# Turning the normalised tokens of the next batch on TensorE instead of by DMA, with three changes of order, in a spectral attention and MLP kernel

**Profiler page.** One profiled execution on the slowest core, in us unless ns is written; L12 is line 12 of the kernel. 1 busy time (PEld: TensorE's weight loads), 2 busy tenths in 40 slices (PEclk: granted clock), 3 DMA queues, 4 the chain that ended last, 5 costly groups with the idle time before them and its releaser, 6 DMA issues.

```text
span 2662.6 us, 33849 instructions; the slowest of 8 cores (2656.7 to 2662.6 us)
## 1 busy us (share of the span) xinstructions
PE 2578.4 (97%) x13120; PEld 1222.7 (46%) x13120; DVE 982.0 (37%) x1464; ACT 567.2 (21%) x652; POOL 220.1 (8%) x419
## 2 busy tenths in 40 slices
PE   2999899999999999999999999999999999999999
PEld 1545344444454444444455444444445544444443
DVE  7572212462246322254235531236324633121112
ACT  5333210230042410032015231013103432101100
POOL 5003000110000200021000110012000020000000
PEclk9999999999999999999999999999999999999999
DMA  9986933674462663375464394247358149222212
GB/s 228 159 139 150 183 113 107 172 201 106 122 149 79 163 143 106 112 205 160 118 140 103 107 183 125 95 143 215 112 133 170 54 107 204 94 107 79 72 65 101
DMA packets 157690, 354.42 MB, mean 133 GB/s; under 512 B 63514, under 2 KB 63642, under 8 KB 156638
## 3 DMA queue, kind: packets, MB, share of 16 engines
q1 hardware_dynamic: 113918, 216.97, 28.1%
q0 software_dynamic: 27488, 89.15, 20.3%
q10 hardware_dynamic: 16128, 46.14, 4.4%
HBM read 347.24 MB, written 75.77 MB: 159 GB/s over the span
## 4 chain that ended last, share of the span: by engine, by line
PE 88%; DVE 6%; DMA 2%; issue 1%; ACT 1%; POOL 1%; DVEq 0%; ACTq 0%; SPq 0%; POOLq 0%
PE pw L516 44%; PE pw L527 25%; PE pw L460 4%; PE pw L697 3%; PE pw L448 3%; PE pw L501 2%; DVE idx_u L851 2%; DVE rN L852 2%; DVE max L850 1%; PE pw L452 1%; DMA oc_s<-rF 1%; PE pw L570 1%; DMA rH<-x 1%; PE pw L555 1%; DVE rH L843 1%
## 5 line engine op out<-in xcount | busy, mean ns | idle before, releaser
L516 PE MATMUL pw<-xnT,rS 128*128 128x512 bf16 x6144 | 1335.4, 379 | 13.5 <-DVE rH L843 5.9
L516 PEld LDWEIGHTS pw<-xnT,rS 128*128 128x128 bf16 x6144 | 598.9, 98 | 738.0 <-issue 22.8
L527 PE MATMUL pw<-rW,rH 128*128 128x512 bf16 x3072 | 674.1, 379 | 0.0
L843 DVE TENSOR_TENSOR rH<-pw,rH 128x1024 bf16<-128x1024 f32 x192 | 234.9, 1223 | 730.2 <-PE pw L516 666.3
L527 PEld LDWEIGHTS pw<-rW,rH 128*128 128x128 bf16 x3072 | 296.2, 98 | 361.8 <-issue 12.7
L1069 ACT ACTIVATE rH<-pw 128x1024 bf16<-128x1024 f32 x192 | 196.6, 1024 | 1231.9 <-PE pw L516 1195.3
L975 DVE SCALAR_TENSOR_TENSOR rN<-pw,rN 128x1024 f32<-128x1024 f32 x64 | 78.3, 1224 | 533.2 <-PE pw L531 533.2
L460 PE MATMUL pw<-rH,rW 128*128 128x512 bf16 x512 | 115.6, 379 | 0.0
L448 PE MATMUL pw<-rH,rW 128*128 128x342 bf16 x512 | 113.2, 308 | 0.1
L697 PE MATMUL pw<-rF 128*128 128x512 bf16 x512 | 111.2, 379 | 0.0
L1032 ACT CAST rH<-pw 128x768 bf16<-128x768 f32 x32 | 25.3, 800 | 333.2 <-DVE rN L980 275.5
(11 more groups left out here) (177 smaller groups left out, 1534.1 us busy)
## 6 DMA issues: line engine op xcount, KB each, us to landing
rS<-gu_s SPq DMA_DIRECT2D x192, 512.0 KB, 4.7
rN<-x SPq DMA_DIRECT2D x112, 512.0 KB, 4.3
out<-rN ACTq DMA_DIRECT2D x64, 512.0 KB, 2.7
rW<-Wqkv POOLq DMA_DIRECT2D x32, 768.0 KB, 26.1
rW<-wd POOLq DMA_DIRECT2D x24, 1024.0 KB, 35.0
gu_s<-gu POOLq DMA_DIRECT2D x24, 512.0 KB, 11.9
xn_s<-rN ACTq DMA_DIRECT2D x48, 256.0 KB, 2.3
rH<-x SPq DMA_DIRECT2D x16, 512.0 KB, 14.2
```

Of the source, the lines that this page charges most:

```text
L516: m = t.matmul(pw[u.slot][:, HALF[eta]], gw[buf][:, g, dc, :], xnT[:, dc, at:at + 512], start=(dc == 0), stop=(dc == 7))
L527: t.matmul(pw[u.slot][:, HALF[eta]], hT[:, hc, i * 128:(i + 1) * 128], wd[:, hc, HALF[eta]], start=(hc == 0), stop=False)
L843: v.tensor_mul(hT[:, hc, :], pw[u.slot][:, :], hT[:, hc, :]) \
```

**Starting point.**

| what | value |
|---|---|
| time, median of 3 (lowest to highest) | 2668.15 us (2666.73 to 2670.67) |
| profiled execution: its time, its span | 2664.13 us, 2662.6 us |
| PE busy | 2578.4 us (97%), 13120 matmuls |
| DVE, ACT, POOL busy | 982.0, 567.2, 220.1 us |
| granted TensorE clock of the cores | 0.998 to 1.000 of full speed |
| chain that ended last | PE 88%, DVE 6%, DMA 2% |
| gate and up matmuls (L516) | 1335.4 us busy, x6144 |
| DMA transposes to `xnT` | x48, median 5.1 us to landing |

**Task.**

```python
xn = layernorm(x)                                  # x: 32 batches x 2048 tokens x 1024
# attention: real FFT over the tokens, 64 frequencies chosen for each of 16 heads
q_freq, k_freq, v_freq = (rfft(heads(xn @ W + b), axis=2) for W, b in (q, k, v))
_, idx = top_k(abs(q_freq).mean(-1), 64)
attn = softmax((q_top.real * k_top.real).sum(-1) / sqrt(64))
out_freq = broadcast(q_freq.mean(2)); out_freq.at[idx].set(attn * v_top.real)
att = irfft(out_freq, n=2048) @ Wo + bo
# MLP with integer weights, hidden size 3072
h = silu(xn @ wg.T / 127) * (xn @ wu.T / 127)
out = x + att + h @ wd.T / 127
```

**Modification.**

- TensorE turns the 16 tiles of the next batch, 8 after the gate and up chunks 3 to 10 of the second half, 8 after its down products; ScalarE copies each from PSUM to `xnT`. The first 8 tiles are no longer stored to DRAM; the other 8 are stored and loaded back (`load_xn`). The DMA transposes are gone.
- At the start, the load of the forward tables `fwd` is issued after all 16 tiles of x instead of after 12.
- In the top-k loop, the fourth of the gate-times-up products is issued after round 7 of 8 (`it` = 6) instead of after round 8.
- The sine sums (`cm`) come before the last four products with Wo, on TensorE and on ScalarE.
- `fold_done` counts four steps per batch instead of two, and the first two groups of the transform wait for the third of them, the rest for the fourth.

```diff
--- before.py
+++ after.py
@@ -199,9 +199,9 @@
         p.fill("wr", b)
+        p.fill("cm", b)
         for i in range(4, 8):
             p.fill("y", b, i)
-        p.fill("cm", b)
         for r in range(8):
@@ -210,8 +210,12 @@
             p.fill("u", b, 1, hc)
+            if b + 1 < NB and hc in TURN_AT:
+                p.fill("t", b + 1, TURN_AT.index(hc))
         for i in range(8):
             p.fill("o", b, 1, i)
+            if b + 1 < NB:
+                p.fill("t", b + 1, 8 + i)
     return p.at
@@ -228,6 +232,8 @@
 LN_AT = list(range(16))
+
+TURN_AT = list(range(3, 11))
@@ -337,7 +343,7 @@
     oc_ld = [E(nc.semaphore(f"oc{i}_ld")) for i in range(2)]
-    xnT_ld = E(nc.semaphore("xnT_ld"))
+    xnr_ld = [E(nc.semaphore(f"xnr{i}_ld")) for i in range(2)]
     out_ready = E(nc.semaphore("out_ready"))
@@ -389,6 +395,7 @@
     res = xs_next
+    xn_re = xn[0:2]
     oc_re = xn[2:4]
@@ -410,7 +417,7 @@
-        return (b - 1) * 4 + t // 4
+        return (b - 1) * 2 + t // 4 - 2
@@ -541,7 +548,7 @@
             t.wait_ge(fwd_ld, 16 * (b + 1))
-            t.wait_ge(fold_done, 2 * (b + 1))
+            t.wait_ge(fold_done, 4 * b + 3)
             for dc in range(8):
@@ -564,6 +571,8 @@
                          start=False, stop=True).then_inc(full[u.slot], 1)
+                if dc == 0:
+                    t.wait_ge(fold_done, 4 * (b + 1))
                 u = begin("im", b, dc)
@@ -595,10 +604,7 @@
-            if b == 0:
-                read_out("t", b, 7)
-            else:
-                t.wait_ge(xnT_ld, 16 * ((b - 1) * 16 + 8))
+            read_out("t", b, 7)
             gate_up(b, 0, 0)
@@ -671,8 +677,6 @@
                         m.then_inc(full[us[g].slot], 1)
-            for i in range(4, 8):
-                through_wo(i)
@@ -684,6 +688,8 @@
             m.then_inc(full[u.slot], 1)
+            for i in range(4, 8):
+                through_wo(i)
@@ -706,14 +712,21 @@
                 down(b, 0, i)
-            if b == 0:
-                read_out("t", b, 15)
-            else:
-                t.wait_ge(xnT_ld, 16 * b * 16)
+            read_out("t", b, 15)
             for hc in range(24):
                 gate_up(b, 1, hc)
+
+                if b + 1 < NB and hc in TURN_AT:
+                    tile = TURN_AT.index(hc)
+                    t.wait_ge(xn_done, (b + 1) * 16 + tile + 1)
+                    transposes(b + 1, tile, xn[tile % 4])
             for i in range(8):
                 down(b, 1, i)
+
+                if b + 1 < NB:
+                    k = b * 8 + i
+                    t.wait_ge(xnr_ld[k % 2], 16 * (k // 2 + 1))
+                    transposes(b + 1, 8 + i, xn_re[k % 2])
@@ -776,15 +789,18 @@
                 then(v.tensor_add(f[4], p8, f[7]))
+
                 if h == 0:
...
                     then(v.tensor_sub(p8, p8, f[7]))
-                    then(v.tensor_copy(p8[0:1, :], f[3][0:1, :]))
+                    v.tensor_copy(p8[0:1, :], f[3][0:1, :]).then_inc(fold_done, 1)
+                    v.wait_ge(fold_done, 4 * b + 1)
                     then(v.tensor_sub(fold[9], f[3], f[6]))
...
                 else:
-                    then(v.tensor_sub(f[7], p8, f[7]))
+                    v.tensor_sub(f[7], p8, f[7]).then_inc(fold_done, 1)
+                    v.wait_ge(fold_done, 4 * b + 3)
                     then(v.tensor_sub(fold[6], f[3], f[6]))
@@ -851,8 +867,8 @@
                                      imm_value=-1.0))
-                if it % 2:
-                    gate_times_up(0, 1 + it // 2)
+                if it in (1, 3, 5, 6):
+                    gate_times_up(0, 1 + (1, 3, 5, 6).index(it))
             then(v.tensor_copy(idx_f[:], idx_u[:]))
@@ -995,10 +1011,10 @@
                 s.wait_ge(pair_done, (k - 4) // 2 + 1)
-            if b == 0 and t >= 4:
-                u = use["t", 0, t - 4]
+            if t >= 4 and (b == 0 or t < 12):
+                u = use["t", b, t - 4]
                 s.wait_ge(full[u.slot], u.full)
-            if b > 0 and t >= 4:
+            if b > 0 and t >= 12:
                 s.wait_ge(xn_st[t % 4], 16 * xn_stores(b, t))
@@ -1118,8 +1134,8 @@
                         m.then_inc(free[u.slot], 1)
-            u = filled("cm", b)
-            s.copy(cm_t, pw[u.slot][0:16, :]).then_inc(free[u.slot], 1)
+                    u = filled("cm", b)
+                    s.copy(cm_t, pw[u.slot][0:16, :]).then_inc(free[u.slot], 1)
             for r in (0, 2, 4, 6):
@@ -1132,10 +1148,14 @@
                             normalise(b + 1, LN_AT.index(hc - 1))
-                        if hc - 2 in LN_AT:
+                        if hc - 2 in LN_AT and LN_AT.index(hc - 2) >= 8:
                             store_xn(b + 1, LN_AT.index(hc - 2))
-                for i in range(1, 9):
-                    store_out(b, j * 8 + i - 1)
+                        if hc in TURN_AT:
+                            xnT_out(b + 1, TURN_AT.index(hc))
+                for i in range(8):
+                    if j == 1 and b + 1 < NB:
+                        xnT_out(b + 1, 8 + i)
+                    store_out(b, j * 8 + i)
         for i in range(2):
@@ -1176,21 +1196,19 @@
-        def transpose_xn(b, t):
-
-            k = (b - 1) * 16 + t
-            q.wait_ge(xn_st[t % 4], 16 * (xn_stores(b, t) + 1))
-            if k:
-                q.wait_ge(xnT_ld, 16 * k)
-            q.dma_start_transpose(out=xnT[:, :, t * 128:(t + 1) * 128], in_=xn_s[t]) \
-                .then_inc(xnT_ld, 16)
+        def load_xn(b, i):
+
+            k = b * 8 + i
+            if i >= 2:
+                filled("t", b + 1, 8 + i - 2)
+            q.dma_start(out=xn_re[k % 2], in_=xn_s[8 + i]).then_inc(xnr_ld[k % 2], 16)
...
             load_x(0, t)
-        q.dma_start(out=fwd, in_=c_in["fwd"]).then_inc(fwd_ld, 16)
         for t in range(12, 16):
             load_x(0, t)
+        q.dma_start(out=fwd, in_=c_in["fwd"]).then_inc(fwd_ld, 16)
         for dst, src in ((sel[:], c_in["sel"]), (eones[:].rearrange("p a c -> p (a c)"), c_in["eones"]),
@@ -1198,7 +1216,7 @@
-                q.wait_ge(fold_done, 2)
+                q.wait_ge(fold_done, 4)
                 filled("t", 0, 15)
@@ -1255,15 +1273,15 @@
                         load_x(b + 1, t)
-                if b + 1 < NB and 5 <= hc < 13:
-                    transpose_xn(b + 1, hc - 5)
                 if hc == 20:
...
                         for i in range(4):
-                            q.wait_ge(xn_st[i], 16 * 4 * (b + 1))
+                            q.wait_ge(xn_st[i], 16 * 2 * (b + 1))
                         q.wait_ge(xn_done, 16 * (b + 2))
+                        for i in range(2):
+                            load_xn(b, i)
                     else:
@@ -1271,11 +1289,10 @@
                 q.dma_start(out=fwd, in_=c_in["fwd"]).then_inc(fwd_ld, 16)
-            for i in range(8):
-                if i >= 2:
-                    load_down(b, 8 + i)
+            for i in range(2, 8):
+                load_down(b, 8 + i)
                 if b + 1 < NB:
-                    transpose_xn(b + 1, 8 + i)
+                    load_xn(b, i)
```

**Effect.** Run time stayed within half a per cent, up by 0.41%.

The changed kernel took 2679.57 us, the median of six runs (lowest 2676.99 us), and its ratio to the kernel before is 1.0041, 95% interval 1.0023 to 1.0059: 0.41% slower, 10.9 us of 2668.15 us (6.1 to 15.7 us). Runs in which a die had a lower clock are left out of every ratio and difference in this document; here that is one of the six. The profiled execution took 2682.42 us; its slowest core is core 3 with a span of 2680.8 us, the other seven lie between 2670.1 and 2673.6 us (before: 2656.7 to 2662.6 us). So the stages are read from core 1 (2672.3 us), and core 3's extra 8 us are not taken for an effect of the change: 4.5 us of them are waits before gate and up products for which the profile shows no releaser, and the kernel before has 2.3 us of these on its own slowest core.

The account below looks back on a forecast made before the run. The prediction took TensorE to bound the kernel where the change acts, with no wait there to hide new work. It summed 21.6 - 5.9 - 1.6 - 1 = +13.1 us, hence about 2681 us, range 2673 to 2688 us.

Parts of the forecast that it names:

- 48 tiles of 0.45 us, 21.6 us: TensorE, three batches of 16 turned tiles: no wait in the second-half gate and up stage hides them, +21.6 us.
- The fourth of the gate-times-up products gives 5.9 us: Top-k loop: issued one round sooner, before TensorE needs its buffer, so the 5.9 us of waits in four batches go.
- Slower, with a chance of 0.86: Outcome for the whole kernel: chances were faster 0.04, same 0.10, slower 0.86.
- The DMA transposes cost TensorE nothing: Second-half gate and up stage: 768 matmuls take 165.93 us with them (batch 0) and without (batch 3).
- ScalarE's evictions and the fifth buffer fill fit into the slack: Gate and up chunks: ScalarE's extra evictions and a fifth PSUM fill per chunk should fit into the ring of buffers' slack.
- The first transform starts 1.6 us sooner: Start of the kernel: it may start two VectorE operations earlier, about 1.6 us once, out of a 6.8 us wait.
- the tables' place behind x gives nothing: Start of the kernel: the forward tables aren't what the start waits for, so loading them later counts 0.
- The sine sums give 1 us: Line 652: they fill part of TensorE's 4.3 us wait for ScalarE, but their copy precedes two needed evictions; counted 1 us.

**Why the prediction was right or wrong.**

The main cause of the measured outcome, 0.41% slower, is TensorE's own time for the 48 tiles of eight transposes that it turns for the next batch: 0.45 us each, on an engine that is busy 97% of the span. With the turning alone the kernel took 1.0065 times the time before (18.4 us between the medians); with the whole change but only one of the eight transposes of a tile it took 0.9977 times, where the whole change took 1.0041 times. The prediction had this mechanism, and its 2681 us lies 1.4 us from the measured 2679.57 us. That closeness is in part luck: a cost that was 1.6 us too high and a gain that was 1.1 us too high nearly cancel.

- *48 tiles of 0.45 us, 21.6 us, "all on the path that sets the end".* This step failed. The price of a tile was right: in the gate and up stage chunks start every 7.36 us instead of every 6.91 us. But the prediction looked for a wait in that stage only, found none, and put the time hidden elsewhere at nothing. The last tile of each batch stands before the next batch's transform, where TensorE had waited 0.36 us for ScalarE; from the last down product to the end of that wait it takes 4.65 us with a turned tile in between and 4.65 us without. So three tiles cost nothing, and in the last batch a wait before the products of the chosen rows is 0.28 us shorter. That leaves 45 x 0.45 - 0.28 = 20.0 us; by batches, the change against the same kernel without the turning, it is 19.9 us.
- *The fourth of the gate-times-up products gives 5.9 us.* This step failed too. That wait goes whole, but 1.1 us in four batches come in two steps later, at the transposes that need the buffer of the fifth product: 4.8 us are left. Alone it made batches 1, 2 and 3 shorter by 1.4, 1.0 and 1.3 us; its ratio of 0.9978 agrees, with an interval of 2.7 to 9.1 us.
- *Slower, with a chance of 0.86.* Too sure. The time did rise beyond its interval, but +13.1 us is only 0.49% of 2668.15 us, and on record a kernel counts as slower from 2% on. By that measure the sum itself spoke for "same", which had 0.10, and the measured 0.41% is "same".
- *The DMA transposes cost TensorE nothing.* Right. It was read from one stage that took 165.93 us both with and without them beside it; the kernel before without any of them took 0.9991 times its time (0.9974 to 1.0008), and its stage again 165.93 us.
- *ScalarE's evictions and the fifth buffer fill fit into the slack.* Right: ScalarE's busy time rose from 567.2 to 616.1 us, and with all 48 evictions but an eighth of the transposes the cost was gone.
- *The first transform starts 1.6 us sooner.* Right for its wait, which fell from 6.8 to 5.2 us; the transform itself started 1.0 us sooner in the median of the cores, whose starts lay between 67.5 and 69.0 us before. That the tables' place behind x gives nothing wasn't tried by itself.
- *The sine sums give 1 us.* About right: the batches without the turning but with all else are some 0.35 us shorter than with the fourth product alone, 1.4 us over four. TensorE's waits there sank from 6.1 to 5.0 us in four batches; 1.7 us of what is left is for the copy of the sums, which now stands ahead of two evictions that the next product waits for.

The sum was 13.1 us; with the terms as they were measured it is 20.0 - 4.8 - 1.4 - 1.6 = 12.2 us. The batches and the start add up to 12.6 us in the medians over the cores. The ratio of the slowest cores' times says 10.9 us, but its interval, 6.1 to 15.7 us, can't tell these sums apart. What stays open is the time of the slowest core without the turning: three runs spread from 2656.24 to 2668.68 us, while the median core span was 7 us below that of the kernel before in one trace.

The Trainium skill, page "VectorE: DVE Perf Modes", section "Rules for kernel authors", advises TensorE for a 128x128 transpose wherever a PSUM destination will do, and the section "The three transpose paths" gives 390 ns for it against 1309 ns by DMA. The order of the two agrees here, though the measures differ (56 ns of TensorE's stream for one of eight, 0.45 us / 8, against 5.1 us until a DMA's tile of eight had landed). The advice does not agree: the kernel became slower by it, as TensorE set the end and the DMA did not.

**What to carry to other kernels.**

Before moving work from a DMA to an engine, look at one stage with the DMA and one without it: where the engine that sets the end takes the same time in both, that DMA holds up nothing there, however slow it looks, and the moved work costs its full time except where it lands in a wait. So look for waits at every place where the moved work will stand, the boundary between batches too, and not only in the longest stage. A last batch that lacks the moved work is a control that comes with the kernel, but not a clean one: here it was 2.5 us shorter, of which 1.7 us remained when the turning was left out and the other changes stayed. When a wait goes, look two steps further for the next one that the same engine sets, and count the difference.

**What the runs showed of the hardware.**

In these traces one 128x128 transpose on TensorE shows 0.22 us from start to end, but it moves the start of the matmul after it by only 0.05 to 0.06 us, and eight by 0.45 us; the length of such a row is no measure of its cost in a stream of matmuls. The stretches of 768 matmuls took 165.93 us with DMA transposes beside them, with the DMA transposes left out, and in the last batch: the traffic to `xnT`, from which they read, did not slow them.
